# Attention of a Macaron block: order of a row maximum, a transpose copy shared by VectorE and ScalarE, and the bank of one key projection

### What is the reference?

```python
def _L0_attn_ref(x, Wq, Wk, Wv, Wo):
    q = (x @ Wq).reshape(B, S, H, dk)      # B, S, H, dk = 8, 512, 16, 64
    k = (x @ Wk).reshape(B, S, H, dk)
    v = (x @ Wv).reshape(B, S, H, dv)
    scores = jnp.einsum('bqhd,bkhd->bhqk', q / math.sqrt(dk), k)
    scores = scores + jnp.where(causal, 0.0, -jnp.inf).astype(scores.dtype)
    attn = jax.nn.softmax(scores, axis=-1)
    out = jnp.einsum('bhqk,bkhd->bqhd', attn, v).reshape(B, S, H * dv)
    return x + out @ Wo
...
    x = x + 0.5 * _L0_ffn_ref(_layernorm(x, axis=-1), ...)
    x = x + _L0_attn_ref(_layernorm(x, axis=-1), ...)
    x = x + 0.5 * _L0_ffn_ref(_layernorm(x, axis=-1), ...)
```

### Which lines change?

Three things are moved. On DVE the row maximum of the narrow scores (`row_max(..., 2)`) comes ahead of the copy of transpose group 0, where it came after it and after the row work of the next chunk. Transpose group 1 is copied in two halves, bank 0 by DVE and bank 1 by ACT; the semaphore `pT_act` then counts two copies for each pair. In slot 4 of each chunk (and slot 5 of the last) the keys are projected into the second bank of psT, ahead of the output projection, instead of into psA; the query projection no longer waits there for the keys' low part, and the next transposes do.

```diff
-        def transposed(p, g):
+        def transposed(p, g, h=slice(0, 2)):
             n = len(PT_GROUPS[g])
             dst = pT[:, p % 2, 8 * g * P:(8 * g + n) * P].rearrange("p (k h c) -> p k h c", h=2, c=DK)
-            src = psT[:, :, 0:n * DK].rearrange("p h (k c) -> p k h c", c=DK)
-            return dst, src
+            src = psT[:, h, 0:n * DK].rearrange("p h (k c) -> p k h c", c=DK)
+            return dst[:, :, h, :], src
...
 # PE, attend
                 pe.wait_ge(s["pT_dve"], 2 * n + 2)
-                pe.wait_ge(s["pT_act"], n + 1)
+                pe.wait_ge(s["pT_act"], 2 * n + 2)
...
 # PE, attn_slot
                 def third_ready():
                     if not (first and p == 0):
                         pe.wait_ge(s["pT_dve"], 2 * n)
+                        pe.wait_ge(s["pT_act"], 2 * n - 1)
 
                 def first_ready():
                     if first and p == 0:
                         pe.wait_ge(s["q_lo"], 2)
                     else:
-                        pe.wait_ge(s["pT_act"], n)
+                        pe.wait_ge(s["pT_act"], 2 * n)
+                    if have_q and special:
+                        pe.wait_ge(s["k_lo"], n + 3)
...
                     project_values((parity + (p >= 5)) % 2, (p + 3) % HP, psT[:, 0, :])
+                if have_q and special:
+                    if not have_v:
+                        pe.wait_ge(s["pT_act"], 2 * n)
+                    project(b2, p2, 1, psT[:, 1, :])
                 if not (first and p < 2):
                     bo, po = ahead(b, p, -2)
                     project_out(bo, po, first)
...
-                    project(b2, p2, 1, psA)
+                elif have_q:
+                    pe.wait_ge(s["k_lo"], n + 3)
                 if have_q:
-                    pe.wait_ge(s["k_lo"], n + 3)
                     project(b2, p2, 0, psA)
...
 # ACT
-            def pT_copy(b, p, early):
+            def pT_copy(b, p, g, early):
                 n = pair(b, p)
-                act.wait_ge(s["pT_ps"], n * NPT + 3)
+                act.wait_ge(s["pT_ps"], n * NPT + g + 1)
                 if not early:
                     act.wait_ge(s["ctx_ps"], n - 1)
-                dst, src = transposed(p, 2)
+                dst, src = transposed(p, g, slice(2 - g, 2))
                 nc.scalar.activation(dst, src, ACT.Copy).then_inc(s["pT_act"], 1)
...
                 if not (first and p == 0):
-                    pT_copy(*ahead(b, p, -1), first and p < 3)
+                    pT_copy(*ahead(b, p, -1), 1, first and p < 3)
+                    pT_copy(*ahead(b, p, -1), 2, first and p < 3)
...
 # DVE, pT_copy and attn_slot
-                nc.vector.tensor_copy(*transposed(p, g)).then_inc(s["pT_dve"], 1)
+                nc.vector.tensor_copy(*transposed(p, g, slice(0, 2 - g))).then_inc(s["pT_dve"], 1)
...
                 if have_q:
                     part_lo(*ahead(b, p, 2), 0, False)
+                if have_s:
+                    row_max(*ahead(b, p, 1), 2)
                 pT_copy(b, p, 0, first and p < 2)
                 if p in (1, 2) and not last:
                     a_rows(b + 1, False, (2 * (p - 1), 2 * (p - 1) + 1))
                 if p == 3 and not last:
                     a_residual(b + 1)
-                if have_s:
-                    row_max(*ahead(b, p, 1), 2)
```

More of the change, by code:

```diff
@@ L647, in attention @@
                 pe.wait_ge(s["pT_dve"], 2 * NC * HP)
+                pe.wait_ge(s["pT_act"], 2 * NC * HP - 1)
                 probT(NC - 1, HP - 1, 2)
@@ L742, in a_xT_high, with part_hi @@
                     .then_inc(s["a_xT_hi"], 1)
-            def part_hi(b, p, which, early):
+            def part_hi(b, p, which, early, special=False):
                 n = pair(b, p)
@@ L749, in part_hi @@
                     act.wait_ge(s["s_ps"], 3 * n - 3)
-                nc.scalar.activation(qk[which][0][:, p % 2, :], psT[:, 1 - which, :] if early else psA,
+                nc.scalar.activation(qk[which][0][:, p % 2, :], psT[:, 1 - which, :] if early else psT[:, 1, :] if special else psA,
                                      ACT.Copy, scale=(float(DK) ** -0.5, 1.0)[which]) \
@@ L818, in attn_slot @@
                 if have_q and special:
-                    part_hi(*ahead(b, p, 2), 1, False)
+                    part_hi(*ahead(b, p, 2), 1, False, True)
                 if p == 1 and not first:
@@ L848, in attention @@
                 ctx_copy(NC - 1, HP - 2, False)
-                pT_copy(NC - 1, HP - 1, False)
+                pT_copy(NC - 1, HP - 1, 1, False)
+                pT_copy(NC - 1, HP - 1, 2, False)
                 ctx_copy(NC - 1, HP - 1, False)
@@ L1123, in a_xT_low, with part_lo @@
                     .then_inc(s["a_xT_lo"], 1)
-            def part_lo(b, p, which, early):
+            def part_lo(b, p, which, early, special=False):
                 n = pair(b, p)
@@ L1129, in part_lo @@
                 hi, lo = [t[:, p % 2, :] for t in qk[which]]
-                ps = psT[:, 1 - which, :] if early else psA
+                ps = psT[:, 1 - which, :] if early else psT[:, 1, :] if special else psA
                 if which == 0:
@@ L1183, in attn_slot @@
                 if have_q:
-                    part_lo(*ahead(b, p, 2), 1, False)
+                    part_lo(*ahead(b, p, 2), 1, False, p == 4 or (p == 5 and last))
                 if p == 2 and not first:
```

### What did one profiled run look like?

How to read it: one execution, slowest core, us unless ns; L and a number is a source line. 1 busy time by engine, 2 the same in 40 slices (tenths; PEclk the granted TensorE clock), 3 DMA queues, 4 the chain that set the end, 5 groups by cost and what they waited for, 6 DMA issues and landing times.

```text
span 1589.8 us, 29574 instructions
## 1 busy us (share of the span) xinstructions
PE 1473.2 (93%) x9664; PEld 977.4 (61%) x9664; DVE 1111.8 (70%) x2413; ACT 772.1 (49%) x1848; POOL 293.5 (18%) x589
## 2 busy tenths in 40 slices
PE   2999999999979989998999889999779999999998
PEld 1666666666655656655665556656446666666665
DVE  6977787777756666766666576666558777877775
ACT  3344333442466656665666566666633443334422
POOL 2100000000133434333433343434320000000000
PEclk9999999999989999999999999999989999999999
DMA  5453333333200000000000000000003333333332
GB/s 175 129 164 103 114 107 106 108 102 114 79 1 1 2 1 1 2 2 2 1 1 1 2 1 1 1 1 1 1 15 121 121 102 119 110 112 121 102 122 86
DMA packets 58841, 97.73 MB, mean 61 GB/s; under 512 B 6144, under 2 KB 15360, under 8 KB 58752
## 3 DMA queue, kind: packets, MB, share of 16 engines
q1 hardware_dynamic: 58752, 96.44, 19.4%
HBM read 92.75 MB, written 3.67 MB: 61 GB/s over the span
## 4 chain that ended last, share of the span: by engine, by line
PE 47%; issue 32%; POOL 16%; DVE 4%; DMA 1%; ACT 0%; POOLq 0%; SPq 0%; DVEq 0%
PE banks L374 17%; POOL work L1281 15%; PE banks L196 9%; PE banks L198 9%; PE banks L197 9%; PE banks L336 1%; PE banks L346 1%; DVE work L1087 1%; DVE work L1059 1%; PE banks L503 0%; POOL pool_pace L1276 0%; DMA bias<-in_gate_bias 0%; DVE bn L897 0%; DMA work<-cw_rows 0%; POOL aw_lo L1270 0%
## 5 line engine op out<-in xcount | busy, mean ns | idle before, releaser
L717 ACT ACTIVATE work<-banks 128x512 f32<-128x512 f32 x336 | 200.5, 597 | 462.5 <-PE banks L198 443.2
L374 PE MATMUL banks<-work,wd 128*128 128x512 f32 x672 | 343.0, 593 | 0.3 <-DVE work L1087 0.3
L1059 DVE TENSOR_TENSOR work<-banks,work 128x512 f32<-128x512 f32 x336 | 231.8, 690 | 153.6 <-ACT work L717 148.7
L772 ACT ACTIVATE work<-banks,nmax 128x512 f32<-128x512 f32 (+3 forms) x512 | 263.7, 527 | 146.5 <-DVE nmax L1143 146.4
L1281 POOL TENSOR_SCALAR work<-work,rrec 128x512 f32<-128x512 f32 (+3 forms) x512 | 261.6, 533 | 1.6
L1158 DVE COPY stage<-banks 128x1024 f32<-128x1024 f32 x128 | 156.7, 1224 | 130.6 <-PE banks L489 130.6
L196 PE MATMUL banks<-xT_hi,wg_hi 128*128 (+1 forms) x336 | 247.5, 737 | 0.0
L1087 DVE TENSOR_TENSOR work<-work 128x512 f32<-128x512 f32 x320 | 225.6, 705 | 15.3 <-DVE work L1059 9.5
L1143 DVE TENSOR_REDUCE nmax<-banks 128x2 f32<-128x1024 f32 (+3 forms) x256 | 195.8, 807 | 4.3 <-PE banks L478 4.3
L374 PEld LDWEIGHTS banks<-work,wd 128*128 128x128 f32 x672 | 126.1, 189 | 34.0 <-DVE work L1087 2.7
L196 PE MATMUL banks<-xT_hi,wu_hi 128*128 (+1 forms) x336 | 133.0, 396 | 0.0
(11 more groups left out here) (122 smaller groups left out, 2155.6 us busy)
## 6 DMA issues: line engine op xcount, KB each, us to landing
work<-cw_rows SPq DMA_DIRECT2D x320, 256.0 KB, 3.1
x<-in_x SPq DMA_DIRECT2D x8, 256.0 KB, 7.5
out_rows<-x SPq DMA_DIRECT2D x8, 256.0 KB, 2.2
cw_rows<-cwT SPq DMA_DIRECT2D x16, 96.0 KB, 1.9
stage<-in_w_gate SPq DMA_DIRECT2D x3, 448.0 KB, 5.5
stage<-in_w_up SPq DMA_DIRECT2D x3, 448.0 KB, 6.2
wd<-in_w_down SPq DMA_DIRECT2D x3, 448.0 KB, 8.4
stage<-in_wq SPq DMA_DIRECT2D x1, 512.0 KB, 3.8
```

Source lines behind the costliest of these rows:

```text
L374: pe.matmul(psY, wd[:, j * P:(j + 1) * P], z[part_slot(j)], start=j == 0, stop=j == HT - 1, skip_group_check=True).then_inc(s["down_ps"], 1)
L717: nc.scalar.activation(silu[j % 2], psG[j % 3], ACT.Silu) \
L772: m = nc.scalar.activation(prob[:, p % 2, i, o:o + w], ps[:, i, so:so + w], ACT.Exp, bias=nmax[:, p % 2, i, qb:qb + 1], accum_out=rsum[:, ...
L1059: tt(gated[j % 3], psU[j % 3], silu[j % 2], ALU.mult) \
```

### How long did it take before?

| | |
|---|---|
| time before, median of 3 runs | 1590.59 us (1587.97 to 1591.92) |
| the profiled execution | 1591.57 us, span 1589.8 us, granted clock 0.99 |
| busy over the span | PE 1473.2 us (93%), DVE 1111.8 us (70%), ACT 772.1 us (49%), POOL 293.5 us (18%) |
| busy in 466 to 1186 us, the attention | PE 648.90 of 720 us, DVE 463.21, ACT 441.87, POOL 264.49; clock 0.98 |

### What did the forecast say?

TensorE was taken to set the pace in the attention, its idle time nearly all handoffs. Early maximum and shared copy 27 us plus keys 12 us made 39 us; 1590.6 - 39 = 1551.6, predicted 1552 us, range 1541 to 1568.

### Faster or slower?

Faster: a run takes 3.7% less time than it did.

| | before | after |
|---|---|---|
| time, median | 1589.28 us (1586.65 to 1591.92, 4 runs) | 1531.99 us (1531.53 to 1533.49, 4 runs) |
| span of the profiled execution | 1589.8 us | 1529.7 us |
| attention: PE busy | 648.90 of 720 us | 630.93 of 660 us |
| attention: DVE, ACT busy | 463.21, 441.87 us | 422.70, 481.43 us |

The ratio is 0.9632 (95% interval 0.961 to 0.9654), a gain of 57 us where 39 us were forecast. The attention, 466 to 1186 us before, ends 60 us earlier in the profiled execution. The feed-forward layers keep their time: the first `rrec` reciprocal of the attention starts at 446.97 us before and at 445.59 after, and behind the attention PE is busy for 398.09 us (from 1186 us before) and 397.98 us (from 1126 after).

The account below looks back on a forecast made before the run.

Parts of the forecast that it names:

- neither replaces the other: Second score group's handoff in attention: early maximum ends exponentials over 1 us earlier, halved copy ends 0.6 us earlier; both count.
- The size of these two: Attention waits for exponentials and transpose copies: 17.5 + 16.1 = 33.6 us without longest waits, of which 27 us was taken.
- each row's longest single wait: Attention wait totals of 21.7 us (DVE transpose copies) and 18.1 us (exponentials): the longest wait of each was left out.
- The three waits: TensorE waits in the attention: DVE copies of transposes 21.7 us, exponentials 18.1 us, low part of the keys 16.6 us.
- The keys: Slot 4 of each chunk: keys in a transpose bank remove the queries' 1.50 us wait, eight times, 12 us.
- The half copies: Second transpose copy, 1.22 us on DVE: ACT half at most 0.61 us, DVE half about the same, ending 0.6 us earlier.
- The delayed first copy: Copy of transpose group 0 on DVE: ends some 1 us later, not needed before the attend matmuls; nothing charged.
- The strongest way to the other side: ACT's half copy queues behind the context copy, 0.45 us later over 62 slots, 28 us, giving 1607 us; slower 0.04.
- the first two: Waits in the attention for DVE's transpose copies, 21.7 us, and for the exponentials, 18.1 us; together 27 us to be gained.

### Why the prediction had the direction and the mechanism right and the size too small

A slot below is the work on one pair of heads, eight to a chunk and 64 in all; the period of a slot is the time from its `rrec` reciprocal on DVE to the next one.

**The main cause.** The kernel went from 1589.28 to 1531.99 us because TensorE's longest recurring handoffs in the attention were taken away. About 42 of the 57 us come from the second score group and its mask: with the early maximum and the shared copy, and the keys as before, the kernel took 1548.24 us. The other 15 to 16 us come from the keys: with them alone it took 1573.5 us.

**Early maximum and shared copy, of which the prediction said that neither replaces the other.** This was right for the pair and is the heart of the matter. The second half of the mask needs both that the scores have run, which wait for the exponentials, and that the copy of transposes has ended. These are two conditions of one instruction. The early maximum alone gained 5 us (1584.69 us), and the wait for the copy rose from 21.7 to 44.2 us; the shared copy alone gained nothing that can be measured (1588.99 us), as ACT's half then stood behind late exponentials and made a new wait of 15.5 us. Together they gained 42 us. The two waits could be added only because both parts were made at once.

**The size of these two, forecast as 27 us: the step that failed.** TensorE's idle time for the two waits, added up over the attention, was 39.8 us. The prediction took off each row's longest single wait (6.2 us together), which left 33.6, and then a fifth more, with nothing in the trace that asked for it. With these two parts and the keys as before the kernel gained 42 us (interval 38 to 46).

The periods of the profiled executions show where. In chunks 1, 3, 5 and 6 a chunk took 89.2 to 89.4 us before and 84.9 to 85.4 with the two parts, 4.2 us less; ordinary slots went from 10.65 to 10.12 us, and those that start in slots 1 to 4 gained 0.46 to 0.63 us, much the same. Chunks 0, 2, 4 and 7 gained 5.5, 3.5, 7.0 and 3.8 us. In the last of them, 2.1 us lie in the period of slot 3 (14.46 to 12.38 us), whose 4.21 us wait is one of those that the prediction left out. There DVE waits for a square root that ACT takes up behind the narrow exponentials, and this chain began earlier too. The waits on the timeline of the kernel before, and then of the whole change:

```profile
1126.77 0.33 DVE L874 RECIPROCAL rstd<-std 128x28 f32<-128x28 f32 x1 [3.32 <-ACT std L665]
...
1130.32 0.29 PE L478 MATMUL banks<-half 64*128 64x128 bf16 x2 [4.21 <-DVE stage L1158]
```

```profile
1075.67 0.33 DVE L884 RECIPROCAL rstd<-std 128x28 f32<-128x28 f32 x1 [2.19 <-ACT std L673]
...
1078.68 0.23 PE L478 MATMUL banks<-half 64*128 64x128 bf16 x2 [2.52 <-DVE stage L1168]
```

The periods account for 36.7 us of the 39.2 us by which the spans of the two profiled executions differ. Part of chunk 4's 7.0 us is not explained: the last period of chunks 2 and 4 is 1.6 to 4.2 us longer than that of their neighbours in every kernel, and by how much differs between the kernels.

The three waits added up without any deduction, 39.8 and 16.6 us, make 56.4 us, close to the 57 measured, but this closeness is in part luck. Of these waits 11.9 us were still there after the change (4.9 and 1.3 for the copies, 3.9 for exponentials, 1.8 for keys), and 18 of the 60 us by which the attention became shorter in the trace stand in TensorE's busy time (648.90 to 630.93 us).

**The keys, forecast as eight times 1.5 us, 12 us.** The mechanism was right: with the whole change but the queries made to wait again for the keys' low part, the kernel took 1547.25 us, and with the keys moved behind the output projection, without the wait, 1534.06 us. So it is the wait that counts, and the place hardly. The size missed by some 4 us. Per ordinary slot 4 the wait alone is 1.56 us, as forecast, and 0.29 us come from the keys' new place and bank; the likely reason, which no run tests by itself, is that they no longer stand behind the split of the next chunk's transposed rows, which releases psA. The last chunk has two such slots instead of one, and one of them waited 3.00 us; that number was there to read, as the longest of the waits for the low part, and the multiplication by eight passed over it. The periods that start in these two slots took 15.20 and 16.02 us before and 13.12 and 12.71 with the keys alone. The granted clock there was 0.79 and 0.89 before, behind the 4.21 us of idle TensorE, and 0.87 and 1.00 with the keys alone (1.0 is the level of 2.4 GHz, and the lower level is 1.2). Of these 5.4 us, 2.8 stand in TensorE's busy time (25.35 to 22.51 us), for the same instructions at the higher granted clock, and 2.6 in its idle time.

**The half copies, forecast as 0.61 us or less on ACT and about the same on DVE.** ACT's took 0.60 us, DVE's 0.69. DVE's two sizes give the reason: 1.22 us for 1024 elements and 0.69 for 512, so 0.53 us for the second 512 and 0.16 us fixed. A half on DVE costs more than half. The Trainium skill, page "VectorE: DVE Perf Modes", section "The TRN2 errata", has 120 cycles and, without the speed-up of a perf mode, one for each element for a copy from PSUM to SBUF at 0.96 GHz, which as an estimate is 0.66 us for 512 and 1.19 for 1024; the trace is 0.03 us above both. In the slot shown above in the trace after the change both halves started at 731.59 us and ran side by side, at 0.60 and 0.69 us, the means of all copies of 512 elements by these two lines (597 ns of 126 on ACT, 692 ns of 63 on DVE). By the Trainium skill, page "PSUM — Partial Sum Buffer", section "Specifications (TRN2)", ScalarE and VectorE can use PSUM in parallel at full rate as long as they are in different banks; the trace agrees, 0.60 and 0.69 us in two banks.

**The delayed first copy, forecast as free.** Right: the copy of transpose group 0 ends about 1 us later, and after the change TensorE waits in all for 4.9 us at the masks for DVE's copies, 2.5 of them the one wait in the last chunk.

**The strongest way to the other side,** in which ACT's half of the copy queues behind the context copy and the kernel becomes slower, was real but had a condition. It shows with the copy shared and the maximum late (the periods of slots 0, 3 and 4 0.38, 0.46 and 0.31 us longer, those of the others shorter); with both parts TensorE waited only once for ACT's half, 0.6 us, and three times, 1.3 us in all, in the whole change. The early maximum is what makes the shared copy pay.

**The slot from which the first two were read** was one with row work of the next chunk on DVE ahead of the maximum, where the scores waited 0.67 us. In ordinary slots (5 and 6) they waited 0.16 us or less, and the mask 0.3 us for the copy; those slots nevertheless gained 0.53 us, as the others did.

### What carries over to other kernels?

When two waits in turn hold the same instruction, test or forecast their removal as a pair: here the parts alone gave 5 us and nothing measurable, and together 42. Before work is handed to a second engine, see when that engine is free at that moment of the loop; if it is not, first start what it is busy with earlier. For the size, take periods of whole slots and the count of slots from the schedule, the last and the first iteration apart, and add the idle time of the rows without a discount that nothing in the trace supports. Such a sum is an estimate: here an ordinary slot gained 0.53 us, of which about 0.2 stood in TensorE's busy time.

### What was not expected?

With the early maximum alone, TensorE's wait for exponentials went from 18.1 us in 43 places to 2.2 in two, and the time moved by 0.3%, since the idle time only changed its name. And the recurring periods of slots 1 to 6 are the same within 0.05 us in nearly all chunks and runs (10.12, 11.21, 10.50 us in three kernels), so that a difference of 0.1 us in a slot can be read from one trace, where whole runs of one kernel differ by up to 9 us (1585.62 to 1594.99 us).
